# Two VectorE jobs moved in between the sides' low parts of a two-layer graph network

## What was changed

In slot k = 1, ScalarE copies the high part of the bias row ahead of the last side's high part and not behind the next layer's weights; VectorE clears `pick_parts` after the means are subtracted, and makes the low part of the bias row between the low parts of the last two sides. In slot k = 2, the negation of `lb_row` and the sum `y_lb`, before one instruction over 128x1536 behind the last side, become one negation and four sums over 128x384 that stand between the sides' low parts. The semaphore `y_lb_ready` is raised five times now, and its reader waits for all five.

```diff
--- before.py
+++ after.py
@@ -990,10 +990,11 @@
             row_hi(k, 3)
             for r in range(DC + 2, 3 * DC):
                 side_hi(k + 1, r)
+                if k == 1 and r == DC + 4:
+                    act.wait_ge(centred, DC + 1)
+                    nc.scalar.copy(b_parts[:, :], b_row[1][:, :]).then_inc(b_hi, 1)
             if k == 1:
-                act.wait_ge(centred, DC + 1)
                 layer_weight_hi(5)
-                nc.scalar.copy(b_parts[:, :], b_row[1][:, :]).then_inc(b_hi, 1)
             if k == 0:
                 layer_weight_hi(3)
                 layer_weight_hi(4)
@@ -1234,6 +1235,19 @@
                 row = stages[1][:, i, :] if i < DC else b_row[1][:, :]
                 nc.vector.tensor_scalar(row, row, means_neg[:, i:i + 1], None, ALU.add).then_inc(centred, 1)
 
+        def clear_picker():
+
+            nc.vector.memset(pick_parts[:, :].bitcast(F32), 0.0).then_inc(pick_ready, 1)
+
+        def split_bias_row():
+
+            dve.wait_ge(pick_ready, 1)
+            for part in range(2):
+                nc.vector.memset(pick_parts[part * HD:part * HD + 1, :].bitcast(F32), 1.0)
+            dve.wait_ge(b_hi, 1)
+            nc.vector.tensor_tensor(b_parts[HD:2 * HD, :], b_row[1][HD:2 * HD, :], b_parts[HD:2 * HD, :].bitcast(F32),
+                                    ALU.subtract).then_inc(b_lo, 1)
+
         def scale_context(k, i):
 
             tiles = PIECES[k][i]
@@ -1252,7 +1266,7 @@
                                                    ALU.subtract, ALU.mult)
                 else:
                     if k == SLOTS - 1:
-                        dve.wait_ge(y_lb_ready, 1)
+                        dve.wait_ge(y_lb_ready, 1 + NT)
                         nc.vector.scalar_tensor_tensor(z[:, n, :], z[:, n, :], fac[:, n:n + 1], lb_neg, ALU.mult,
                                                        ALU.max).then_inc(z_ready, 1)
                     else:
@@ -1270,13 +1284,15 @@
             else:
                 nc.vector.tensor_tensor(y[u][:, n, :], z[:, n, :], y_lb[:, n, :], ALU.add).then_inc(res_done, 1)
 
-        def residual_and_shift(u):
+        def negate_lb():
+
+            dve.wait_ge(wl_lo, 6)
+            nc.vector.tensor_scalar(lb_neg, lb_row[:, :], -1.0, None, ALU.mult).then_inc(y_lb_ready, 1)
+
+        def residual_and_shift(u, n):
 
             dve.wait_ge(x1_ready, u + 1)
-            dve.wait_ge(wl_lo, 6)
-            nc.vector.tensor_scalar(lb_neg, lb_row[:, :], -1.0, None, ALU.mult)
-            nc.vector.tensor_tensor(y_lb, y[u][:, :, :], lb_row[:, :].unsqueeze(1).to_broadcast([P, NT, D]),
-                                    ALU.add).then_inc(y_lb_ready, 1)
+            nc.vector.tensor_tensor(y_lb[:, n, :], y[u][:, n, :], lb_row[:, :], ALU.add).then_inc(y_lb_ready, 1)
 
         def closing_moments(u, i):
             for n in closing_pieces(u)[i]:
@@ -1403,21 +1419,22 @@
             row_lo(k, 3)
             for r in range(DC + 2, 3 * DC):
                 side_lo(k + 1, r)
+                if k == SLOTS - 2 and r == DC + 2:
+                    negate_lb()
+                    residual_and_shift(1, 0)
+                if k == SLOTS - 2 and r == DC + 3:
+                    residual_and_shift(1, 1)
+                    residual_and_shift(1, 2)
+                if k == SLOTS - 2 and r == DC + 4:
+                    residual_and_shift(1, 3)
                 if k == 1 and r == DC + 2:
                     negate_means()
                     centre_rows((0, 1))
                 if k == 1 and r == DC + 3:
                     centre_rows((2, DC))
-            if k == SLOTS - 2:
-                residual_and_shift(1)
-            if k == 1:
-                nc.vector.memset(pick_parts[:, :].bitcast(F32), 0.0).then_inc(pick_ready, 1)
-                dve.wait_ge(pick_ready, 1)
-                for part in range(2):
-                    nc.vector.memset(pick_parts[part * HD:part * HD + 1, :].bitcast(F32), 1.0)
-                dve.wait_ge(b_hi, 1)
-                nc.vector.tensor_tensor(b_parts[HD:2 * HD, :], b_row[1][HD:2 * HD, :], b_parts[HD:2 * HD, :].bitcast(F32),
-                                        ALU.subtract).then_inc(b_lo, 1)
+                    clear_picker()
+                if k == 1 and r == DC + 4:
+                    split_bias_row()
 
         k = SLOTS - 1
         dve.wait_ge(p_done, k * OUTS + VAL)
```

## The computation

```python
for l in range(L):                                    # L = 2
    m_left = jnp.einsum('bsh,oh->bso', h, W_left[l])
    m_right = jnp.einsum('bsh,oh->bso', h, W_right[l])
    u_left = jnp.einsum('bih,bjh->bij', h, m_left) / temper
    u_right = jnp.einsum('bih,bjh->bij', h, m_right) / temper
    u = u_left * adj_tri + u_left * diag_mask + u_right * jnp.swapaxes(adj_tri, 1, 2)
    delta_exp_u = jnp.exp(u) * adj
    attention = delta_exp_u / (jnp.sum(delta_exp_u, axis=2, keepdims=True) + 1e-10)
    h_lin = jnp.einsum('bsh,oh->bso', h, W_lin[l]) + b_lin[l]
    ctx = jnp.matmul(attention, h_lin)
    h = jax.nn.relu(_layer_norm(ctx, ln_a[l], ln_b[l]))
x = _layernorm(x + h)
```

## The kernel as it stood

| | |
|---|---|
| median of 3 runs | 327.57 us |
| profiled execution, device time | 327.23 us |
| its slowest core's span | 325.5 us (cores: 322.3 to 325.5) |
| mean granted clock of the cores | 0.982 to 0.994 |
| TensorE busy | 302.2 us (93%) |
| VectorE busy | 239.1 us (73%) |
| ScalarE busy | 194.0 us (60%) |
| GpSimd busy | 113.7 us (35%) |
| chain that ended last, TensorE's share | 76% |

### Profiler output for the unedited kernel

How to read it: one execution, slowest core, us unless ns; L and a number is a source line. 1 busy time by engine, 2 the same in 40 slices (tenths; PEclk the granted TensorE clock), 3 DMA queues, 4 the chain that set the end, 5 groups by cost and what they waited for, 6 DMA issues and landing times.

```text
span 325.5 us, 5718 instructions; the slowest of 8 cores (322.3 to 325.5 us)
## 1 busy us (share of the span) xinstructions
PE 302.2 (93%) x1956; PEld 254.3 (78%) x1956; DVE 239.1 (73%) x575; ACT 194.0 (60%) x419; POOL 113.7 (35%) x123
## 2 busy tenths in 40 slices
PE   1999999999999889899999999999998999999990
PEld 0778867787777556687779968999897998889990
DVE  2699676978978796776756993566967569569885
ACT  4477896979878877788741544048430275234565
POOL 5099169920001910045040901910025100275154
PEclk9999999999999969999999999999999999999997
DMA  6823683794423249000018300100000000000013
GB/s 145 229 94 97 165 226 92 235 234 98 101 73 81 51 94 321 6 3 1 3 17 241 123 2 0 46 28 1 0 2 0 0 3 0 0 2 1 0 50 145
DMA packets 17772, 24.49 MB, mean 75 GB/s; under 512 B 3280, under 2 KB 10960, under 8 KB 17744
## 3 DMA queue, kind: packets, MB, share of 16 engines
q1 hardware_dynamic: 17744, 24.13, 27.0%
HBM read 14.95 MB, written 1.57 MB: 51 GB/s over the span
## 4 chain that ended last, share of the span: by engine, by line
PE 76%; DVE 10%; issue 6%; ACT 3%; DMA 2%; POOL 1%; SPq 0%; POOLq 0%; DVEq 0%; ACTq 0%
PE bank L641 14%; PE bank L489 12%; PE bank L692 9%; PE bank L710 8%; PE bank L666 7%; PE bank L457 7%; PE bank L505 7%; PE bank L482 5%; PE bank L464 3%; DVE sm L1070 2%; DMA x_raw<-in_xT 2%; PE bank L685 1%; DVE pT L1079 1%; DVE stats L1105 1%; PE bank L617 1%
## 5 line engine op out<-in xcount | busy, mean ns | idle before, releaser
L822 ACT ACTIVATE sm<-sm,least 128x512 f32<-128x512 f32 x96 | 69.4, 723 | 15.0 <-DVE least L1070 13.9
L1070 DVE CUSTOM_DVE_ANT_0 sm<-bank,bias 128x512 f32<-128x512 f32 x96 | 65.1, 683 | 11.5 <-PE bank L482 10.7
L489 PE MATMUL bank<-ident,sm 128*128 128x128 f32 x384 | 59.4, 278 | 4.7 <-DVE pT L1079 4.4
L489 PEld LDWEIGHTS bank<-ident,sm 128*128 128x128 f32 x384 | 46.4, 142 | 20.8 <-issue 8.4
L1079 DVE COPY pT<-bank 128x512 f32<-128x512 f32 x48 | 32.9, 686 | 13.8 <-PE bank L489 13.8
L482 PE MATMUL bank<-k_stack,q_stack 96*128 96x512 f32 x96 | 41.9, 436 | 0.0
L457 PE MATMUL bank<-xs,weights 128*128 128x512 f32 x108 | 34.7, 441 | 6.8 <-ACT xs L795 6.7
L830 ACT COPY pT<-bank 128x512 f32<-128x512 f32 x48 | 27.7, 576 | 13.9 <-PE bank L489 13.4
L641 PE MATMUL bank<-xs,weights 128*128 128x512 f32 x108 | 29.4, 406 | 0.5 <-DVE xs L1140 0.5
L457 PEld LDWEIGHTS bank<-xs,weights 128*128 128x128 f32 x108 | 20.9, 208 | 10.8 <-issue 6.3
L1486 POOL TENSOR_TENSOR weights<-x_raw,weights 128x1152 fp32r<-128x1152 f32 x3 | 8.0, 2675 | 60.7 <-ACT weights L840 60.7
(11 more groups left out here) (174 smaller groups left out, 600.3 us busy)
## 6 DMA issues: line engine op xcount, KB each, us to landing
q_stack<-q_hi_part SPq DMA_DIRECT2D x40, 64.0 KB, 2.0
k_stack<-k_hi_part SPq DMA_DIRECT2D x40, 64.0 KB, 2.0
aT<-in_adjT SPq DMA_DIRECT2D x2, 1024.0 KB, 7.8
x_raw<-in_xT SPq DMA_DIRECT2D x6, 256.0 KB, 4.9
y<-in_x SPq DMA_DIRECT2D x2, 768.0 KB, 7.7
q_stack<-q_lo_part SPq DMA_DIRECT2D x20, 64.0 KB, 2.0
bias<-in_adj SPq DMA_DIRECT2D x1, 1024.0 KB, 8.6
k_stack<-k_lo_part SPq DMA_DIRECT2D x16, 64.0 KB, 2.0
```

The lines of the kernel that those rows point to most:

```text
L489: last = nc.tensor.transpose(ps_t[T % 2][:, m * P:(m + 1) * P], sm[:, T % RING, m * P:(m + 1) * P], ident[:, :])
L822: nc.scalar.activation(tile, tile, ACT.Exp, bias=least[:, T % RING:T % RING + 1], scale=-1.0, accum_out=sums[G % 2][:, n, j:j + 1]).then_i ...
L1070: nc.vector.tensor_tensor_reduce(out=sm[:, T % RING, :], in0=ps_s[T % 3][:, :], in1=bias[u][:, t // HG, :], scale=1.0, scalar=BIG, op0=ALU ...
```

## Measured

Run time went down by 0.75%.

The changed kernel took 324.85 us, median of 4 runs (324.54 to 325.79); the kernel before, now with 4 runs, 327.31 us (326.92 to 327.65). The ratio is 0.9925, with a 95% interval of 0.9905 to 0.9945: 2.46 us less, and by the interval 1.8 to 3.1 us less.

The account below looks back on a forecast made before the run. The prediction took TensorE to bound the kernel, its matmuls gapless except for one wait in each of two stretches. Removing both, 1.48 + 0.48 = 1.96 us, gave 327.57 - 1.96 = 325.6 us, range 324.9 to 326.6 us.

Parts of the forecast that it names:

- the size of the two stalls: TensorE's waits in the third context of two phases, 1.48 and 0.48 us, both vanish: 1.96 us gained.
- The jobs fit the idle pieces: VectorE's idle 1.35 us ahead of each low part holds two quarter sums of about 0.6 us, or the bias row.
- VectorE in time for the first context: In both phases VectorE meets the first context when done, about 2 us before TensorE wants the bank.
- Kept to the end: TensorE has no other wait before the last contexts, so the gain reaches the end nearly whole: 325.6 us.
- The first read of a context: Falling into GpSimd's work on the weights, it might be held as b_parts was: about 1.1 us gain remains, 326.5 us.
- A second stretch at a lower clock: Another 8.1 us slice at 0.6 of full speed would cost 3.3 us, ending at 328.9 us; slower overall had chance 0.05.

## Review

### Why the direction was right and the size was not

**The main cause.** Two small VectorE jobs stood just ahead of VectorE's read of the first context of a phase: the low part of a bias row, and the sum of y and a shift row. (A context is one product of attention weights and values; four of them use two PSUM banks by turns.) Both overlapped with GpSimd work and ran long, 2.72 and 2.57 us. VectorE therefore read the first context late, and TensorE, which needs that bank for the third context, stood still once in each phase. The change moved both jobs into idle pieces of VectorE in which GpSimd is idle as well. The stretch of context matmuls fell from 10.24 to 8.49 us and from 9.24 to 8.49 us, together 2.50 us; core by core, on all eight, the two fell by 2.46 to 2.51 us. The time fell from 327.31 to 324.85 us, 2.46 us less. With the bias row's move alone the time fell by 1.54 us, with the sum's move alone by 0.85 us.

**What made the jobs late.** With both jobs left in their old places and GpSimd's work only put behind them, the bias row took 0.55 us and the sum 1.75 us, both stalls vanished, and the kernel took 325.71 us against 328.54 us before on the same chip, a ratio of 0.9924 (0.9904 to 0.9945; 2.50 us less by the ratio) where the change has 0.9925. So it was the overlap with GpSimd, more than the work or its place, that held TensorE up. The prediction had named GpSimd's work beside the bias row but not beside the sum, where the trace of the kernel before has it too (276 to 290 us; `m_ends` and `h_ends` are GpSimd's corner copies, sums over 128x384):

```profile
283.15 1.05 POOL L1508 TENSOR_TENSOR m_ends<-m_left 128x384 f32<-128x384 f32 x1 [29.67 <-DVE m_right L1146]
...
284.17 2.51 POOL L1508 TENSOR_TENSOR h_ends<-hT 128x384 f32<-128x384 f32 x1
```

The Trainium skill states in "SBUF — State Buffer", section "Who interferes with whom", that a VectorE instruction with two inputs in SBUF contends with a GpSimd instruction that reads SBUF, and that the later one waits until the other is done. The traces agree: before, `b_parts` started 0.36 us after GpSimd's weight job and ended 0.41 us after it (244.99 and 244.58); the sum (283.25 to 285.82) started 0.10 us after GpSimd's `m_ends` and ended 1.62 us after it (284.20); and GpSimd's `h_ends`, which started during the sum, took 2.51 us and ended 0.86 us after it (286.68), where it takes 1.01 us without it. Each time the later one ended 0.13 to 0.15 us sooner after the other than it takes alone (0.55, 1.75 and 1.01 us), so the wait covered nearly all of the other's time.

**The step that failed: the size of the two stalls.** The prediction took the gain to be the idle times that the profile lists ahead of the two stalled matmuls, 1.48 + 0.48 = 1.96 us. Measured from start to start the stalls cost 1.75 and 0.75 us, 0.27 us more each, 2.50 us together; with one job moved alone the traces gave 1.76 us for the first and 0.75 us for the second. The idle time is counted from the listed end of the last matmul. But in an unbroken row a matmul is listed with 0.33 us while the next starts about 0.18 us after it (8.49 / 48), so about 0.15 us of every stall hides behind that end; and the 24 matmuls behind a stall take 4.36 us to the next line (250.23 - 245.87, and 290.80 - 286.44), 0.12 us more than 24 of an unbroken row (4.24). Why those 24 take longer no run here shows. The Trainium skill says in "Perfetto Trace Analysis", section "Tensor Engine Instruction (MATMUL, LD_WEIGHTS)", that a matmul's end is estimated and not observed; the listed ends here lie about 0.15 us behind the next start, which fits that but does not prove it. The prediction was 325.6 us, within 324.9 to 326.6; the time of 324.85 us is 0.05 us below that range. Of the 0.75 us between forecast and measurement 0.50 is this step (2.46 - 1.96), and the rest is the kernel before, whose median was 327.57 us when the forecast was made and 327.31 us with one more run. Either of the two alone would have left the time inside the range (327.57 - 2.46 = 325.1 us, or 327.31 - 1.96 = 325.35 us); it took both. The times alone do not separate a gain of 1.96 us from one of 2.50 us, as the interval is 1.8 to 3.1 us; the traces do.

**The jobs fit the idle pieces.** A quarter of the sum was put at 0.6 us and two in a piece of 1.35 us. They took 0.55 and 1.02 us, and the bias row 0.55 us; VectorE was idle for 0.41 to 0.88 us more in each piece. They fitted, as said. That 0.6 us came so close is partly luck: it is a quarter of the 2.57 us that the sum took beside GpSimd. Alone the sum takes 1.75 us, a quarter of which is 0.44 us, and the four pieces took 2.12 us together, more than the sum in one instruction.

**VectorE in time for the first context.** It was said to start about 2 us before TensorE wants the bank. In the first phase it is 1.87 us (24 matmuls of 0.177 us after 240.24 is 244.49; it starts at 242.62). In the second it is only 1.25 us (284.29 - 283.04), since VectorE waits there for ScalarE's square of the context, which the forecast left out. Either is enough, so both stalls vanished as said.

**Kept to the end.** Nothing took the gain back: from the first context of the second slot to that of the last, TensorE needed 68.63 us before (308.62 - 239.99) and 66.12 us after (306.36 - 240.24), 2.51 us less, which is the two stalls and nothing else. From there to the end of the span it was 16.9 us in both.

**The two ways to a worse end.** The first read of a context might have been held by GpSimd's weight job, as the bias row had been, for a gain of 1.1 us. It took 0.61 us in the midst of that job, as it does without it; one of its two tensors is in PSUM. The Trainium skill, in the section on interference named above, says that a VectorE instruction with at most one input in SBUF, outside the modes that use both ports, does not contend with GpSimd, and the trace agrees. A second stretch at a lower clock, which would have ended at 328.9 us, did not come: the changed kernel's cores had mean granted clocks of 0.981 to 0.993, those of the kernel before 0.982 to 0.994, and the two profiled cores 0.981 and 0.982. So the clock is not where the gain came from either.

### What to carry to other kernels

When a short VectorE job takes several times what its size asks, look at what GpSimd does in the same microseconds before moving the job: letting GpSimd wait for it can be worth as much as a new place, if GpSimd's work has slack. Price a stall of TensorE by the distance between the starts of the matmuls around it, against an unbroken stretch of the same matmuls, and not by the idle time alone. Where two banks are used in turns, as here, a late first read of a phase stops TensorE, so keep VectorE clear of side jobs just ahead of it.

### What the runs showed of the hardware

- A stall of TensorE cost 0.27 us beyond its listed idle time, the same for a stall of 1.48 us (1.75 us from start to start) and for one of 0.48 us (0.75 us), in context matmuls of 386 columns.
- A VectorE subtraction over 32x384 with both inputs in SBUF took 0.55 us alone and 2.72 us beside a GpSimd subtraction of 2.67 us that had started first. A sum over 128x1536 took 1.75 us alone and 2.57 us beside GpSimd's sums over 128x384, one of which had started first; the next, which started during VectorE's sum, grew from 1.01 to 2.51 us in turn. In these three cases the one that started later paid.
- A VectorE instruction over 128x384 with one input in SBUF and the others in PSUM took 0.61 to 0.62 us whether GpSimd was at work or not.
